# Moving the low parts of the output weights, the residual's load and one value projection in a fused attention kernel

### Which function is being tuned?

```python
q, k, v = x @ w_q, x @ w_k, x @ w_v            # 32, 8, 8 heads of 128
lq = x @ w_lq                                   # 1024 x 128
lk, lv = lq @ w_lk, x @ w_lv                    # 32 heads of 128
q, k, lk = rope(q), rope(k), rope(lk)
attn = causal_attn(q, repeat(k, 4), repeat(v, 4), SCALE)
lat = causal_attn(q, lk, lv, SCALE)
x = layernorm(x + attn @ w_o + lat @ w_lo)
...
x = layernorm(x + top1_lora(x))
```

### What does the change do?

Four things move. The low part of the output weights is subtracted on GpSimd, after the normalization of tiles 17 and 25, and no longer on VectorE in slots 27 and 31; its high part is made in slots 16 and 24. The residual's load is issued from ScalarE's queue after the latent query, not from SyncE's ahead of the weights, and VectorE waits for it only before the first output row. A pair's last value projection leaves the units and runs in slot 6 of the attention, in bank 6. In the second pair the eight rotated units are interleaved with others in another order.

```diff
-EARLY_UNIT = 3
+EARLY_UNIT = 2
...
-OUT_AFTER = (9, 11)
+OUT_HI_SLOT = (16, 24)
+OUT_LO_TILE = (17, 25)
...
-    [("q", 0, 0), ("q", 0, 1), ("lk", 0, 0), ("v", 0), ("lk", 0, 1), ("v", 1), ("q", 1, 0), ("q", 1, 1), ("lk", 1, 0), ("v", 2), ("lk", 1, 1), ("v", 3), ("v", 4), ("v", 5), ("v", 6), ("v", 7)],
+    [("q", 0, 0), ("lk", 0, 0), ("q", 0, 1), ("v", 0), ("lk", 0, 1), ("q", 1, 0), ("v", 1), ("lk", 1, 0), ("q", 1, 1), ("v", 2), ("lk", 1, 1), ("v", 3), ("v", 4), ("v", 5), ("v", 6), ("v", 7)],
...
+LATE = ({6: 17}, {6: 15})
...
+def regular(pair):
+
+    return len(UNITS[pair]) - len(LATE[pair])
+
+
+def bank_of(pair, u):
+
+    return 4 + u % BANKS if u < regular(pair) else O_BANKS[u - regular(pair)]
...
-            sp.wait_ge(q["x_lo_made"], CT)
-            sp.dma_start(acc[:], x).then_inc(q["res_in"], 16)
...
                         if EARLY + MID <= k < TILES:
                             scores(g, pair, k)
+                        if k in LATE[pair]:
+                            unit(g, pair, LATE[pair][k])
...
+            act.wait_ge(q["x_lo_made"], CT)
+            nc.scalar.dma_start(acc[:], x).then_inc(q["res_in"], 16)
...
                     for k in range(SLOTS):
+                        if k in LATE[pair]:
+                            values_hi(g, pair, LATE[pair][k])
...
+                        if k in OUT_HI_SLOT:
+                            output_weights_hi(g, pair, OUT_HI_SLOT.index(k))
...
+                        if k in OUT_LO_TILE:
+                            part = OUT_LO_TILE.index(k)
+                            src, h, l = output_weights(part, pair)
+                            pool.wait_ge(q["wo_hi"], per_pair(g, pair, len(OUT_PARTS), part + 1))
+                            nc.gpsimd.tensor_tensor(l, src, h, ALU.subtract).then_inc(q["wo_lo"], 1)
...
-            dve.wait_ge(q["res_in"], 16)
...
-                if m in OUT_AFTER:
-                    part = OUT_AFTER.index(m)
-                    src, h, l = output_weights(part, pair)
-                    dve.wait_ge(q["wo_hi"], per_pair(g, pair, len(OUT_PARTS), part + 1))
-                    lo(l, src, h).then_inc(q["wo_lo"], 1)
...
+                        if k in LATE[pair]:
+                            values_lo(g, pair, LATE[pair][k])
...
                     for y, t in enumerate(OUT_ORDER):
+                        if y == 0:
+                            dve.wait_ge(q["res_in"], 16)
```

More of the change, by code:

```diff
@@ L125, in hi_at, with unit_in_bank @@
 def hi_at(pair, u):
-    return [r for r in range(ROPES[pair]) if ROPE_UNITS[pair][r] + HI_LAG == u]
+    return [r for r in range(ROPES[pair]) if min(ROPE_UNITS[pair][r] + HI_LAG, regular(pair) - 1) == u]
 def ropes_until(pair, kind, a):
     return max(r for r, u in enumerate(ROPE_UNITS[pair]) if UNITS[pair][u][:2] == (kind, a)) + 1
+def regular(pair):
+    return len(UNITS[pair]) - len(LATE[pair])
+def bank_of(pair, u):
+    return 4 + u % BANKS if u < regular(pair) else O_BANKS[u - regular(pair)]
+def unit_in_bank(pair, u):
+    return max(x for x in range(u) if bank_of(pair, x) == bank_of(pair, u))
 def slot_of_rope(pair, r):
@@ L368, in unit @@
                 kind, x = UNITS[pair][u][:2]
-                bank = 4 + u % BANKS
+                bank = bank_of(pair, u)
                 if u >= BANKS:
-                    bank_read(g, pair, u - BANKS)
+                    bank_read(g, pair, unit_in_bank(pair, u))
                 if kind == "v":
@@ L417, in turn_probs @@
                     elif T_BANKS[u] >= 4:
-                        bank_read(g, pair, max(x for x in range(len(UNITS[pair])) if 4 + x % BANKS == T_BANKS[u]))
+                        bank_read(g, pair, max(x for x in range(regular(pair)) if bank_of(pair, x) == T_BANKS[u]))
                     for b in range(b0, b1):
@@ L472, in _ @@
                 for pair in range(PAIRS):
-                    for u in range(len(UNITS[pair])):
-                        if u == len(UNITS[pair]) - EARLY_UNIT:
+                    for u in range(regular(pair)):
+                        if u == regular(pair) - EARLY_UNIT:
                             for n in range(EARLY):
                                 scores(g, pair, n)
-                        if u == len(UNITS[pair]) - 1:
+                        if u == regular(pair) - 1:
                             for n in range(EARLY, EARLY + MID):
@@ L543, in output_hi, with output_weights_hi @@
                 hi(output_part(n)[0], product_of(n)).then_inc(q["o_hi_made"], 1)
-                if m in OUT_AFTER:
-                    part = OUT_AFTER.index(m)
-                    load_landed(act, g, f"{OUT_PARTS[part]}{pair}")
-                    src, h, _ = output_weights(part, pair)
-                    hi(h, src).then_inc(q["wo_hi"], 1)
+            def output_weights_hi(g, pair, part):
+                load_landed(act, g, f"{OUT_PARTS[part]}{pair}")
+                src, h, _ = output_weights(part, pair)
+                hi(h, src).then_inc(q["wo_hi"], 1)
             def probs_hi(g, pair, n):
@@ L564, in exponentials, with values_hi @@
                                      accum_out=row_sum[:, n % 8:n % 8 + 1]).then_inc(q["exped"], 1)
+            def values_hi(g, pair, u):
+                t, v0 = UNITS[pair][u][1], pair
+                act.wait_ge(q["val_mm"], per_pair(g, pair, ST, t + 1))
+                hi(val_hi[:, v0:3, t, :], ps[:, bank_of(pair, u), HD * v0:3 * HD].rearrange("p (a d) -> p a d", d=HD)
+                   ).then_inc(q["val_hi_made"], 1)
             def rope_hi(g, pair, r):
@@ L599, in _ @@
                         if UNITS[pair][u][0] == "v":
[L600 to L603, removed]
+                            values_hi(g, pair, u)
                     for k in range(SLOTS):
+                        if k in LATE[pair]:
+                            values_hi(g, pair, LATE[pair][k])
                         if k in O_SLOT:
@@ L639, in _ @@
             pool.sem_inc(q["wlk_lo_made"], SEED)
+            pool.sem_inc(q["wo_lo"], SEED)
             chain = [0]
@@ L692, in lo @@
                 return nc.vector.tensor_tensor(dst, src, h, ALU.subtract)
-            dve.sem_inc(q["wo_lo"], SEED)
             dve.sem_inc(q["out_added"], SEED)
@@ L733, in values_lo @@
                 dve.wait_ge(q["val_hi_made"], per_pair(g, pair, ST, t + 1))
-                lo(val_lo[:, v0:3, t, :], ps[:, 4 + u % BANKS, HD * v0:3 * HD].rearrange("p (a d) -> p a d", d=HD),
+                lo(val_lo[:, v0:3, t, :], ps[:, bank_of(pair, u), HD * v0:3 * HD].rearrange("p (a d) -> p a d", d=HD),
                    val_hi[:, v0:3, t, :]).then_inc(q["val_lo_made"], 1)
@@ L766, in output_lo @@
                 lo(l, product_of(n), h).then_inc(q["o_lo_made"], 1)
-                if m in OUT_AFTER:
-                    part = OUT_AFTER.index(m)
-                    src, h, l = output_weights(part, pair)
-                    dve.wait_ge(q["wo_hi"], per_pair(g, pair, len(OUT_PARTS), part + 1))
-                    lo(l, src, h).then_inc(q["wo_lo"], 1)
             with dve.Fori(0, GROUPS) as g:
                 for pair in range(PAIRS):
-                    last = len(UNITS[pair]) - 1
+                    last = regular(pair) - 1
                     for u in range(last + 1):
```

### Where does the old version spend its time?

How to read it: one execution, slowest core, us unless ns; L and a number is a source line. 1 busy time by engine, 2 the same in 40 slices (tenths; PEclk the granted TensorE clock), 3 DMA queues, 4 the chain that set the end, 5 groups by cost and what they waited for, 6 DMA issues and landing times.

```text
span 2070.8 us, 39439 instructions
## 1 busy us (share of the span) xinstructions
PE 2000.7 (97%) x12640; PEld 1812.1 (88%) x12640; DVE 1418.5 (68%) x3388; ACT 1059.0 (51%) x2445; POOL 1059.7 (51%) x873
## 2 busy tenths in 40 slices
PE   6999999999999999999999999999999999999994
PEld 5988989898898988989899898988989899898983
DVE  5767757586685757857577685767757587585766
ACT  3644627366272644727356372654727456273641
POOL 4636455373653636545374654646455373653620
PEclk9999999999999999999999999999999999999997
DMA  5010010100101010000100001010010100100001
GB/s 173 1 44 1 22 35 1 44 1 22 35 10 35 2 55 1 20 26 1 56 1 22 24 1 55 1 40 5 22 35 1 44 1 22 35 1 31 2 11 41
DMA packets 19367, 50.86 MB, mean 25 GB/s; under 512 B 5824, under 2 KB 7872, under 8 KB 19008
## 3 DMA queue, kind: packets, MB, share of 16 engines
q1 hardware_dynamic: 19136, 48.00, 6.9%
HBM read 45.89 MB, written 2.10 MB: 23 GB/s over the span
## 4 chain that ended last, share of the span: by engine, by line
PE 45%; issue 29%; POOL 20%; DVE 3%; ACT 2%; POOLq 0%; DVEq 0%; ACTq 0%
POOL probs L685 14%; PE ps L334 14%; PE ps L336 13%; PE ps L335 13%; PE ps L420 4%; POOL probs L676 3%; POOL ql_lo L680 2%; POOL pt_lo L661 1%; DVE probs L752 1%; POOL k_lo L680 1%; ACT probs L563 1%; DVE stats L816 0%; DVE pt_lo L692 0%; ACT val_hi L534 0%; PE ps L512 0%
## 5 line engine op out<-in xcount | busy, mean ns | idle before, releaser
L685 POOL TENSOR_TENSOR probs<-probs,inv_sum 128x640 f32<-128x640 f32 (+7 forms) x512 | 586.4, 1149 | 458.8 <-DVE inv_sum L759 458.2
L752 DVE CUSTOM_DVE_ANT_0 probs<-ps,mask 128x640 f32<-128x640 f32 (+7 forms) x512 | 384.2, 753 | 141.4 <-PE ps L336 94.9
L563 ACT ACTIVATE probs<-probs,neg_max 128x640 f32<-128x640 f32 (+7 forms) x512 | 396.6, 775 | 104.7 <-DVE neg_max L752 94.4
L692 DVE TENSOR_TENSOR pt_lo<-ps,pt_hi 128x512 fp32r<-128x512 f32 (+3 forms) x768 | 397.9, 546 | 64.5 <-ACT pt_hi L534 62.5
L534 ACT ACTIVATE pt_hi<-ps 128x512 fp32r<-128x512 f32 (+3 forms) x768 | 346.4, 486 | 165.4 <-PE ps L420 162.5
L334 PE MATMUL ps<-pt_hi,val_hi 128*128 128x256 f32 x1216 | 353.8, 291 | 0.0
L420 PE MATMUL ps<-ident,probs 128*128 128x128 f32 x2304 | 338.4, 274 | 11.2 <-DVE pt_lo L692 9.1
L335 PE MATMUL ps<-pt_lo,val_hi 128*128 128x256 f32 x1216 | 342.7, 282 | 0.0
L336 PE MATMUL ps<-pt_hi,val_lo 128*128 128x256 f32 x1216 | 342.5, 282 | 0.0
L420 PEld LDWEIGHTS ps<-ident,probs 128*128 128x128 f32 x2304 | 272.1, 140 | 43.0 <-DVE pt_lo L692 18.2
L534 ACT ACTIVATE ql_hi<-probs 128x512 fp32r<-128x512 f32 x128 | 80.9, 632 | 422.1 <-POOL probs L676 422.1
(11 more groups left out here) (100 smaller groups left out, 4023.1 us busy)
## 6 DMA issues: line engine op xcount, KB each, us to landing
raw<-wo SPq DMA_DIRECT2D x32, 512.0 KB, 3.3
raw<-wq SPq DMA_DIRECT2D x16, 512.0 KB, 3.8
raw<-wlv SPq DMA_DIRECT2D x16, 512.0 KB, 3.8
raw<-wkv SPq DMA_DIRECT2D x8, 512.0 KB, 3.3
acc<-xT SPq DMA_DIRECT2D x4, 512.0 KB, 6.5
acc<-x SPq DMA_DIRECT2D x1, 2048.0 KB, 7.7
wlk_raw<-wlk SPq DMA_DIRECT2D x16, 128.0 KB, 3.1
out<-acc SPq DMA_DIRECT2D x8, 256.0 KB, 2.4
```

The lines of the kernel that those rows point to most:

```text
L563: nc.scalar.activation(dst, dst, ACT.Exp, bias=neg_max[:, n % 8:n % 8 + 1], scale=-1.0, accum_out=row_sum[:, n % 8:n % 8 + 1]).then_inc(q[ ...
L685: nc.gpsimd.tensor_tensor(b, b, inv_sum[:, k % 8:k % 8 + 1].to_broadcast([P, b.shape[-1]]), ALU.mult).then_inc(q["normed"], 1)
L692: return nc.vector.tensor_tensor(dst, src, h, ALU.subtract)
L752: nc.vector.tensor_tensor_reduce(out=probs_of(n).rearrange("p (b n) -> p b n", b=b), in0=scores_of(n), in1=mask[:, S - w:S].rearrange("p ( ...
```

### How fast was the old version?

| what | value |
|---|---|
| profiled execution, time | 2072.64 us |
| its span | 2070.8 us |
| PE busy | 2000.7 us (97%) |
| DVE busy | 1418.5 us (68%) |
| ACT busy | 1059.0 us (51%) |
| POOL busy | 1059.7 us (51%) |
| granted TensorE clock, mean | 0.991 |

### What was expected?

The prediction took TensorE, busy for 97% of the span, to bound the kernel. Its terms, 8 + 7 + 1 + 5 = 21 us off 2072 us, gave 2051 us, with a range of 2041 to 2064 us.

### Faster or slower?

New time over old: 0.9785, so faster.

The changed kernel takes 2026.47 us, the median of 4 runs (2023.68 to 2030.02), against 2071.97 us before: a ratio of 0.9785, 95% interval 0.9772 to 0.9797. That is 45.5 us less. The profiled execution is the fastest of the four, with a span of 2021.7 us against 2070.8 us, 49.1 us less.

The account below looks back on a forecast made before the run.

Parts of the forecast that it names:

- only TensorE's own idle time could be won: Whole kernel: TensorE is busy 97% of the span; in the loop its waits on VectorE sum to 20.1 us.
- Output weights, 8 us of 9.1 us: Loop: transposes stalled by VectorE's 2140 ns subtraction of output weights; moving it to GpSimd wins 8 of 9.1 us.
- Last value projection in slot 6 as a filler: First attention slots: scores wait for a row maximum; about 2 us of filler for TensorE wins 7 of 9.1 us.
- Order of the rotated units: Loop: waits from rotated units in a row, which the new order parts; wins 1 of 1.9 us.
- Residual's load behind the weights: Kernel start: query weights no longer wait behind the residual; about 4 us earlier, perhaps more by faster matmuls, counted as 5 us.
- The rival: Before the first transposes: one unit less makes each of 16 pairs wait 2 us for softmax; 2091 us; slower, chance 0.06.

### Why the kernel became faster, and where the prediction was right or wrong

The kernel became 45.5 us faster (2026.47 us, where 2051 us was forecast) because TensorE, which every other engine feeds, waited less for VectorE, and the largest piece by far comes from where the output weights' low part is made. Made in slots 27 and 31 of a pair on VectorE, as before, it held up a row maximum and two sets of transposes in every pair. Moved alone to GpSimd after tiles 17 and 25 it gave 26.3 us; moved alone to slots 18 and 26 and left on VectorE it gave 25.7 us; with only the high part early and the low part back in slots 27 and 31 it gave nothing (2072.27 against 2071.55 us). One subtraction took 2140 ns in slots 27 and 31 and 1206 ns in slots 18 and 26, so these runs don't tell apart how much of the cost is the crowded slot and how much the longer instruction. The other three parts, each alone, gave 9.4 us (a value projection later), 6.4 us (the residual's load later) and 4.9 us (another order of the units).

- *That only TensorE's own idle time could be won, and that the loop held 9.1 + 9.1 + 1.9 = 20.1 us of it.* That TensorE's waits were what could be won was right; their sum was wrong, and this is the step that failed. The waits were read from the matmul row, where each matmul's bar covers the start of the next and hides short stalls. The weight-load row of the same profile shows 22.1 + 18.2 + 5.8 = 46.1 us behind VectorE before and 10.2 us after. The 35.9 us that went are most of the 40.8 us by which the loop became shorter. On its own row the forecast was close: 16 of the 20.1 us were to go, and 18.3 went. Every term taken from that row came out too small in time because the row lists too little. The argument that a TensorE busy for 97% leaves only its idle time has the same gap: the busy time fell by 21.7 us with the same matmuls.
- *Output weights, 8 us of 9.1 us.* The mechanism was right and the size off by a factor of three: the part alone measured 26.3 us. The matmul row shows one wait of 0.57 us in each of 16 pairs; the weight-load row shows three, of 0.30, 0.38 and 0.77 us, 23.2 us in all. The one of 0.30 us is a wait for a row maximum, a kind that the prediction put under the value projection alone. That GpSimd has the time was right as well, but it isn't what brought the gain: VectorE had the time too, nine and five slots earlier in the pair.
- *Last value projection in slot 6 as a filler, 7 us of the 9.1 us of waits for a row maximum.* Alone it measured 9.4 us. It takes the wait of 0.80 us from the first pair; in the second a new one of about 0.6 us stands in its place, as a unit less stands ahead of the scores.
- *Order of the rotated units, 1 us of 1.9 us.* Alone it measured 4.9 us; on the weight-load row these waits fell from 5.8 to 1.5 us.
- *Residual's load behind the weights, 5 us: 4 us of idle time and something for the clock.* Right in its mechanism and near in size: alone it measured 6.4 us, and in the profiled execution of the full change the start was 8.0 us shorter. Of these, 4.2 us are TensorE's idle time before the first projection (6.80 to 2.65 us), 2.4 us are the time from there to the first rotation, as the projections no longer ran at 1.2 GHz, and 1.4 us are matmuls ahead of it that ended earlier, which differs from execution to execution.
- *The rival, in which the kernel ends slower because a unit less stands ahead of the first transposes and each pair waits 2 us for the softmax.* Such a wait did come, but with about 0.6 us in every second pair, and was paid for by the filler in slot 6.

The sum of 21 us should have been near 46 us, and the range, which ended at 2041 us, was built around the short sum.

### What carries over to other kernels?

Where TensorE bounds, price its stalls by the weight-load row, not the matmul row: bars of pipelined matmuls overlap, and waits of 0.30 and 0.38 us vanished beneath them here, while one of 0.77 us showed as 0.57 us; in 16 pairs these three came to 23 us where the row showed 9 us. Before moving work to another engine, try it on the same engine in another slot, and compare how long the instruction takes in each; here the slot was worth all 26 us and the engine nothing. A load that nothing needs until late doesn't belong in a queue ahead of the one that everything waits for, and an idle time cut short at the start can save the clock's fall as well, as it did in one of two profiles here.

### What did the runs show of the hardware?

One subtraction of 128x1024 elements, both inputs in SBUF, took VectorE 1206 ns in slots 18 and 26 but 2140 ns in slots 27 and 31, and 2576 ns there when its high part was made early and it didn't wait for it. The kernel before has its two subtractions of a pair beside GpSimd's normalization:

```profile
615.97 1.68 POOL L685 TENSOR_TENSOR probs<-probs,inv_sum 128x896 f32<-128x896 f32 x1 [1.17 <-DVE inv_sum L759]
616.45 2.28 DVE L692 TENSOR_TENSOR val_lo<-raw,val_hi 128x1024 fp32r<-128x1024 f32 x1 [0.24 <-ACT val_hi L534]
...
625.37 1.90 POOL L685 TENSOR_TENSOR probs<-probs,inv_sum 128x1024 f32<-128x1024 f32 x1 [1.00 <-DVE inv_sum L759]
626.34 2.00 DVE L692 TENSOR_TENSOR val_lo<-raw,val_hi 128x1024 fp32r<-128x1024 f32 x1 [0.52 <-ACT val_hi L534]
```

In all 32 VectorE ended 1.08 us after GpSimd, whether it had begun 0.5 or 1.0 us after it. The kernel with the high part early and the low part late has the same:

```profile
615.28 1.68 POOL L688 TENSOR_TENSOR probs<-probs,inv_sum 128x896 f32<-128x896 f32 x1 [1.15 <-DVE inv_sum L762]
615.44 2.60 DVE L695 TENSOR_TENSOR val_lo<-raw,val_hi 128x1024 fp32r<-128x1024 f32 x1
```

GpSimd began 0.16 us earlier and ended at 616.96 us; VectorE ended at 618.04 us, again 1.08 us later, nearly as long as the whole instruction takes undisturbed. With the low part on VectorE in slot 18 it is the other way round:

```profile
589.25 1.21 DVE L695 TENSOR_TENSOR val_lo<-raw,val_hi 128x1024 fp32r<-128x1024 f32 x1
589.41 1.94 POOL L688 TENSOR_TENSOR probs<-probs,inv_sum 128x512 f32<-128x512 f32 x1 [0.21 <-DVE inv_sum L762]
```

VectorE began first and kept its 1.21 us, and GpSimd's 128x512 tile took 1.94 us where the kernel before has a mean of 1043 ns for it; it ended 0.89 us after VectorE. Whoever comes second seems to stand still until the first is through. The Trainium skill says so, in SBUF — State Buffer, "SBUF: two separate sides": the two engines share a pair of ports as an exclusive lock, which binds VectorE when it reads two inputs from SBUF while GpSimd's instruction reads SBUF too. The three timelines agree. VectorE's 2140 ns in slots 27 and 31 hold 0.9 us of standing still. An estimate from the timeline before says that this may be most of the cost: at 1206 ns the first subtraction would have ended 1.07 us earlier and the second 0.79 us, more than each stall of TensorE that follows them (0.30 and 0.38 us, then 0.77 us). No run has the subtraction undisturbed in those slots, so how much of the 26 us would be left there stays open.

The four runs of the full change spread over 6.3 us with mean granted clocks of 0.994 down to 0.991, the four of the kernel before over 1.5 us, and 18 more of it over 3.7 us. The kernel with the residual's load moved alone spread as widely (2064.41 to 2070.49 us). Both now leave TensorE idle for around 3 us at the start, and in one profile the clock then fell and in the other it didn't; that this makes the spread is an inference, as only one timeline of each is at hand.
